# Scattering expert outputs in the expert stage, plain reads in the combine, and alternating array halves in an encoder

## The chip, the core and the metric

The kernel runs on one core of a Trainium2 chip. The core has a matrix engine (TensorE, "PE" in the rows), a vector engine (VectorE, "DVE"), an engine for functions (ScalarE, "ACT"), a general one (GpSimd, "POOL") and a queue engine (SyncE, "SP"), which run their own instruction streams and wait for each other on semaphores. Transfers between the device memory and the on-chip memory run on 16 DMA engines; SyncE issues the plain ones, GpSimd the indexed ones (rows picked or placed by a list of row numbers). The metric is the device time of one launch in microseconds.

## The reference, cut to what matters

The input is 64 images of 49 tokens (3136 tokens of width 192). The chain is: patch embedding, latent attention, a routed mixture of 128 experts, a four-layer encoder with two softmaxes per head, and a second mixture of 8 experts. Two parts matter here. The routed mixture, with x the 3136 x 192 tokens:

```
sig = sigmoid(x @ Wg.T);  topk_idx = top_k(sig + e_bias, 6);  w = sig[topk_idx] / sum * 2.5
for each expert e: up to CAP = 192 of its (token, weight) pairs, the rest dropped
yb  = (silu(xb @ Wg_e) * (xb @ Wu_e)) @ Wd_e         # xb: the tokens of the slots, 192 x 192
routed[token] += w * yb[slot];   h = layernorm(x + routed + shared(x))
```

and the attention of each of the four encoder layers, with 12 heads of 16:

```
s1 = 1 - cos(c, c) + eye;  p1 = softmax(s1);  s2 = q k / 4;  p2 = softmax(s2)
ctx = (0.5 p1 + 0.5 p2) @ v;  x = layernorm(ctx @ Wo + bo + x);  then an MLP and a layernorm
```

All of it is float32.

## The kernel before

The work is a row of blocks, one after another, each ended by a barrier of all engines. Tokens are taken in 32 turns of two images, 98 rows each (`PAIR = 98`, `TURNS = 32`). In every block each engine has its own loop over turns, written by hand with its semaphore waits; the order of the code is the order on the engine.

**Router** (`block_router_and_shared_expert`). SP loads the weights and clears a list `slot_token` in device memory, one 32-bit number for each of the 128 x 192 slots. Each turn DVE finds the six experts of every token and the slot in each (tile `into`); GpSimd writes the token number into `slot_token` with six indexed DMAs (L619), waits until they have landed, and only then lets DVE overwrite `into`. DVE also keeps the six slot numbers of each token in `keep_rows` (L600), and the six weights in `keep_w`.

**Routed experts** (`block_routed_experts`). 64 pairs of experts. GpSimd gathers the token rows of a pair with three indexed DMAs of 128 rows (L683). PE transposes them (L695), multiplies with the up weights (L710, L715) and the down weights (L726, L735, L739); ACT copies the result into `ex_ys`, first a third (L773), then the rest (L778). SP streams the weights (two buffers) and stores `ex_ys` into `slot_out`, in slot order, with one DMA for each pair (L651). The shape of the down products matters for the prediction: L735 writes 128 output partitions, L739 writes 64, first for one expert of the pair into the lower half, then for the other into the upper half, and so on in turn.

**Combine** (`block_combine`). For each turn GpSimd copies the row numbers, gathers the six expert rows of each of 98 tokens from `slot_out` with six indexed DMAs (L866), and in between computes the reciprocal root of the layernorm (L871). DVE adds the six rows with their weights in a chain of six operations (L915), takes mean and variance (L917 to L922), waits for GpSimd's root, and writes the normed rows `xn` (L925). PE transposes `xn` (L900), ACT copies the transpose and the rows out (L889, L891) and then fetches the weights of the next turn (L887), for which DVE waits. Two buffers of gathered rows (`cb_G`) let GpSimd run two turns ahead at most. SP loads the first layer's weights of the encoder.

**Encoder** (`block_bert`). Each layer has an attention over 32 turns, run as a pipeline with up to three turns in hand, and an MLP over 8 groups of four turns. Within a turn of the attention PE does, in this order: the projections c, q, k (L1057), the norms of c (L1095), half of the values, the transposes of the probabilities `P` of the turn before (L1106, 12 products), the scores of q and k (L1069 into `ba_p` from `ba_kd`), the context products (L1124, 12 products), the rest of the values, a transpose (L1133), the scores of c (L1069 from `ba_cd`), and the output projection (L1147). The two images of a turn lie in the two halves of 64 output partitions (for L1069 and L1124) or of 64 input partitions (L1106). In all three the loop over the images (`for im`) is the outer one, so that all products of one half stand before those of the other:

```
for im in range(2):
    for i in range(NI):
        mm = pe.matmul(p["p2"][64 * im:64 * im + 64, i * 32:(i + 1) * 32], ...)
```

Around them: ACT takes the exponential of the scores of c (L1346), GpSimd multiplies it (L1394), DVE normalises it and adds the two into `P` (L1232), then makes `kd` (L1238), and GpSimd makes `cd` (L1403, L1406), for which the next scores of c wait.

Of the kernel before, what the change touches and what calls it, by code (L numbers as in the profile page):

```python
# [15 lines left out]
F32 = mybir.dt.float32  # L16
I32 = mybir.dt.uint32
ALU = mybir.AluOpType
# [16 lines left out]
EXPERTS, TOPK, CAP, INTER = 128, 6, 192, 464  # L35
FC = 116
# [420 lines left out]
def block_router_and_shared_expert(nc, d, keep):  # L457

    with ExitStack() as ctx:
# [9 lines left out]
        tokens = ctx.enter_context(nc.sbuf_tensor("rt_tokens", [PAIR, TURNS], I32))  # L469
        token = ctx.enter_context(nc.sbuf_tensor("rt_token", [PAIR, 1], I32))  # L470
        zeros = ctx.enter_context(nc.sbuf_tensor("rt_zeros", [128, SCOLS], I32))
# [3 lines left out]
            "row2 code wsel s8 w6 none into rows token landed kept g_ps u_ps sg inter out_ps Y", setup="imm weights start zeros cleared scattered")  # L475
        loads = [(b["wg"], d["wg"]), (b["ebias"], d["e_bias"]), (b["before"], d["before"]), (b["ones"], d["ones"]), (b["slot0"], d["slot0"]), (b["shift"], d["shift"]), (b["wsg"], d["wsg"]),
                 (b["wsu"], d["wsu"]), (b["wsd"], d["wsd"]), (tokens, d["token"])]
# [54 lines left out]
        def _(dve):  # L532
            dve.memset(zeros[:], 0).then_inc(s["zeros"], 1)
# [4 lines left out]
            with dve.Fori(2, TURNS + 2) as n:  # L538
# [61 lines left out]
                dve.tensor_scalar(keep["rows"][:, t, :], b["s8"][:], -1.0, 0.0, ALU.add, ALU.max).then_inc(s["rows"], 1)  # L600
# [4 lines left out]
        def _(pool):  # L605
            pool.sem_inc(s["imm"], 1)
            pool.wait_ge(s["weights"], 16 * len(loads))
            pool.wait_ge(s["cleared"], 16)
            with pool.Fori(2, TURNS + 2) as n:
                m, t = n - 1, n - 2  # L610
                pool.tensor_copy(token[:], tokens[:, bass.ds(t, 1)]).then_inc(s["token"], 1)
# [5 lines left out]
                pool.wait_ge(s["token"], n)  # L617
                for k in range(TOPK):
                    pool.indirect_dma_start(d["slot_token_rows"], bass.IndirectOffsetOnAxis(ap=into[:, k:k + 1], axis=0), token[:], None,  # L619
                                            bounds_check=ROWS - 1, oob_is_err=False).then_inc(s["scattered"], 16)  # L620
# [5 lines left out]
def block_routed_experts(nc, d, keep):  # L626

    with ExitStack() as ctx:
        b = buffers(ctx, nc, "ex", wgu=(128, 4, WGU), wdn=(128, 4, NF * WIDTH), xe=(128, 2, 3, 256), xT=(128, 2, 2, 2, CAP),
                    sg=(FC, NF, CAP), inter=(FC, 4, NF, CAP), ys=(128, 2, 3, WIDTH))  # L630
        ids = ctx.enter_context(nc.sbuf_tensor("ex_ids", [128, SCOLS], I32))
        p = banks(ctx, nc, "ex", gu=2048, pT=1024, y=1024)
        s = signals(ctx, nc, "ex", "x_ps xT gu0 gu1 gu2 gu3 sg0 sg1 sg2 sg3 in0 in1 in2 in3 y0_ps y1_ps ys0 ys1", dma="st0 st1",
                    setup="imm ids xe0 xe1 wg0 wg1 wg2 wg3 wd0 wd1")
        gu, sg, inter = (tuple(s[f"{n}{f}"] for f in range(NF)) for n in ("gu", "sg", "in"))
        wg, wd, xe, stored = (s["wg0"], s["wg1"], s["wg2"], s["wg3"]), (s["wd0"], s["wd1"]), (s["xe0"], s["xe1"]), (s["st0"], s["st1"])
# [4 lines left out]
        def _(sp):  # L641
# [11 lines left out]
            sp.dma_start(ids[:], d["slot_token"]).then_inc(s["ids"], 16)  # L653
# [4 lines left out]
            with sp.Fori(0, PAIRS // 2 - 1) as j:  # L658
                for u in range(2):
# [8 lines left out]
                    store(i, u)  # L668
            store(PAIRS - 2, 0)
            store(PAIRS - 1, 1)  # L670
            for u in range(2):
                sp.wait_ge(stored[u], 16 * (PAIRS // 2 + 1))

        @block.gpsimd
        def _(pool):
            pool.sem_inc(s["imm"], 1)
            pool.wait_ge(s["ids"], 16)

            for i in range(PAIRS):
                if i > 1:  # L680
                    pool.wait_ge(s["x_ps"], i)
                for c in range(3):
                    pool.indirect_dma_start(b["xe"][:, i % 2, c, :], None, d["x_flat"], bass.IndirectOffsetOnAxis(ap=ids[:, 3 * i + c:3 * i + c + 1], axis=0),  # L683
                                            bounds_check=TOKENS - 1, oob_is_err=False).then_inc(xe[i % 2], 16)

# [75 lines left out]
        def _(act):  # L761
# [34 lines left out]
        def _(dve):  # L796
# [15 lines left out]

            turned(0, 0)
# [21 lines left out]
def block_combine(nc, d, keep, w):  # L835

    with ExitStack() as ctx:
        b = buffers(ctx, nc, "cb", G=(PAIR, 2, TOPK, WIDTH), w6=(PAIR, TOPK), a=(PAIR, TOPK, WIDTH), st=(PAIR, 6), mv=(PAIR, 2),
# [1098 lines left out]
```

## Time and profile before

| | |
|---|---|
| median of 3 runs | 4992.44 us (4988.48 to 4997.32) |
| the profiled execution | 4993.49 us, its span 4991.7 us |
| granted TensorE clock, mean | 0.85 |
| PE busy | 4066.9 us (81%) |
| weight load of PE busy | 3358.2 us (67%) |
| DVE busy | 2310.0 us (46%) |
| GpSimd busy | 1932.1 us (39%) |
| ACT busy | 1782.9 us (36%) |
| DMA: plain queue, indexed queue | 14.9% and 4.8% of 16 engines' span |

The busy shares are means over the whole span, while the blocks have different limits, so they must be read by stage. A granted clock of 1.0 is 2.4 GHz, one of 0.5 is 1.2 GHz; values between are mixtures over the stretch. In a row of the trace the time in brackets is how long the engine sat idle before the instruction, with what ended that wait.

### The profile page before, as it was taken

The numbers are of one execution on the slowest core, as the hardware profiler recorded it, in microseconds if no ns is written. First come the engines' busy times: TensorE is split into PE (matmuls) and PEld (weight loads), VectorE is DVE, ScalarE is ACT, GpSimd is POOL, SyncE is SP. The second block draws the span as 40 slices with busy tenths as digits, with TensorE's granted clock in tenths as the row PEclk, the third lists the DMA queues.
The fourth block names the chain that finished last, engine by engine and source line by source line (L and its number), as shares of the span: only waits on it lengthen the run. The fifth ranks groups of instructions, "written<-read, shape, count | busy, mean of one in ns | idle before, by whom it ended". The sixth has DMA issues, their size and how long they took to land. (4 is left out here: it accounts for less than half of the span.)

```text
span 4991.7 us, 95674 instructions
## 1 busy us (share of the span) xinstructions
PE 4066.9 (81%) x32090; PEld 3358.2 (67%) x32090; DVE 2310.0 (46%) x5962; ACT 1782.9 (36%) x4771; POOL 1932.1 (39%) x2093
## 2 busy tenths in 40 slices
PE   7999799699999980049989899889989899877880
PEld 6777699688888870037767677667767677656880
DVE  6888467322222223346652566336652566334113
ACT  4555344222222210025542455335542455321330
POOL 0111255422222227745553555335553455421116
PEclk9999799899999995567779778887779778886995
DMA  1000000266666642200000000000000000012552
GB/s 45 24 25 25 26 0 0 87 209 209 210 208 209 209 156 64 47 18 0 0 3 5 11 0 0 8 11 0 0 1 7 11 0 0 0 53 88 171 169 67
DMA packets 113904, 296.66 MB, mean 59 GB/s; under 512 B 31946, under 2 KB 55530, under 8 KB 113714
## 3 DMA queue, kind: packets, MB, share of 16 engines
q1 hardware_dynamic: 83458, 243.82, 14.9%
q0 software_dynamic: 30384, 52.05, 4.8%
q8 instruction: 34, 0.56, 0.0%
q14 instruction: 28, 0.23, 0.0%
HBM read 262.29 MB, written 33.48 MB: 59 GB/s over the span
## 5 line engine op out<-in xcount | busy, mean ns | idle before, releaser
L806 DVE TENSOR_TENSOR ex_inter<-ex_gu,ex_sg 116x192 f32<-116x192 f32 x512 | 150.5, 352 | 683.9 <-ACT ex_sg L767 683.9
L683 POOL DMA_INDIRECT ex_xe<-x_rows,ex_ids x192 | 191.6, 998 | 684.7 <-PE ex_pT L695 631.9
L710 PE MATMUL ex_gu<-ex_xT,ex_wgu 128*116 128x192 f32 x2048 | 368.0, 333 | 15.3 <-DVE ex_xT L800 13.1
L710 PEld LDWEIGHTS ex_gu<-ex_xT,ex_wgu 128*116 128x116 f32 x2048 | 329.0, 181 | 51.8 <-issue 50.8
L767 ACT ACTIVATE ex_sg<-ex_gu 116x192 f32<-116x192 f32 x512 | 127.8, 336 | 513.2 <-PE ex_gu L715 513.2
L1406 POOL TENSOR_TENSOR ba_cd<-ba_cT,ba_own 96x588 f32<-96x588 f32 x256 | 293.6, 1167 | 10.0
L1157 PE MATMUL ba_p<-keep_XT,lw_wi 97*128 (+3 forms) x768 | 269.0, 506 | 2.1 <-issue 1.6
L1179 PE MATMUL ba_p<-lw_wo,bf_h 128*98 128x192 f32 x1536 | 256.9, 327 | 11.9 <-ACT keep_XT L1372 11.9
L1394 POOL TENSOR_TENSOR ba_E<-ba_E,ba_eye 128x588 f32<-128x588 f32 x128 | 186.5, 1457 | 204.6 <-ACT ba_E L1346 204.6
L900 PE MATMUL cb_p<-keep_ident,cb_xn 98*96 98x98 f32 x64 | 17.9, 383 | 302.6 <-DVE cb_xn L925 302.6
L1179 PEld LDWEIGHTS ba_p<-lw_wo,bf_h 128*98 128x98 f32 x1536 | 247.4, 165 | 18.7 <-issue 18.1
L1124 PEld LDWEIGHTS ba_p<-ba_V,ba_PT 128*64 128x64 f32 x3072 | 228.8, 176 | 36.9 <-issue 19.4
L866 POOL DMA_INDIRECT cb_G<-slot_out,cb_rows x192 | 202.0, 1052 | 81.0 <-issue 51.1
L1367 ACT ACTIVATE bf_h<-ba_p 128x392 f32<-128x392 f32 x192 | 95.5, 497 | 378.4 <-PE ba_p L1157 378.4
L1124 PE MATMUL ba_p<-ba_V,ba_PT 128*64 128x32 f32 x3072 | 225.0, 254 | 4.5 <-ACT ba_PT L1333 4.5
L1269 DVE TENSOR_TENSOR bf_y<-ba_p,bf_hb 98x192 f32<-98x192 f32 x128 | 45.8, 358 | 385.4 <-PE ba_p L1179 385.4
L1069 PE MATMUL ba_p<-ba_kd,ba_qT 96*64 96x294 f32 x1024 | 183.1, 476 | 50.2 <-issue 23.8
L1157 PEld LDWEIGHTS ba_p<-keep_XT,lw_wi 96*128 96x128 f32 (+1 forms) x768 | 149.1, 196 | 107.7 <-issue 12.8
L1069 PE MATMUL ba_p<-ba_cd,ba_cT 96*64 96x294 f32 x1024 | 218.2, 558 | 3.6 <-issue 3.6
L900 PEld LDWEIGHTS cb_p<-keep_ident,cb_xn 98*96 98x96 f32 x64 | 7.6, 173 | 313.0 <-issue 313.0
L619 POOL DMA_INDIRECT slot_token<-rt_token,rt_into x192 | 187.7, 978 | 75.8 <-issue 75.8
L945 POOL TENSOR_TENSOR ba_rstd<-ba_ve,keep_half 98x1 f32<-98x1 f32 x128 | 139.8, 1092 | 197.3 <-DVE ba_ve L1226 197.3
(302 smaller groups left out, 9957.7 us busy)
## 6 DMA issues: line engine op xcount, KB each, us to landing
ex_wgu<-wgu SPq DMA_DIRECT2D x128, 696.0 KB, 5.6
ex_wdn<-wdn SPq DMA_DIRECT2D x64, 768.0 KB, 4.7
mx_cur<-wa SPq DMA_DIRECT2D x57, 675.0 KB, 4.1
slot_out<-ex_ys SPq DMA_DIRECT2D x64, 288.0 KB, 4.8
la_xp<-xp SPq DMA_DIRECT2D x32, 294.0 KB, 2.8
moe_out<-mx_ob SPq DMA_DIRECT2D x57, 96.0 KB, 4.0
mx_w<-w SPq DMA_DIRECT2D x1, 4608.0 KB, 14.7
slot_token<-rt_token,rt_into POOLq DMA_INDIRECT x192, 2.1
```

The lines of the kernel that those rows point to most:

```text
L619: pool.indirect_dma_start(d["slot_token_rows"], bass.IndirectOffsetOnAxis(ap=into[:, k:k + 1], axis=0), token[:], None, bounds_check=ROWS ...
L683: pool.indirect_dma_start(b["xe"][:, i % 2, c, :], None, d["x_flat"], bass.IndirectOffsetOnAxis(ap=ids[:, 3 * i + c:3 * i + c + 1], axis=0 ...
L710: pe.matmul(bank[half][f], w[:, at:at + FC], x[:, 0, :], start=half == 0, stop=False)
L806: dve.tensor_tensor(b["inter"][:, at, f, :], p["gu"][0:FC, 512 * f + CAP:512 * f + 2 * CAP], b["sg"][:, f, :], ALU.mult).then_inc(inter[f], 1)
L866: pool.indirect_dma_start(b["G"][:, u, k, :], None, d["slot_out_rows"], bass.IndirectOffsetOnAxis(ap=rows[:, u, k:k + 1], axis=0), bounds_ ...
L945: pool.tensor_tensor(b["rstd"][:], b["ve"][:], keep["half"][:], ALU.pow).then_inc(s["rstd"], 1)
L1069: mm = pe.matmul(ps[64 * im:64 * im + 64, 512 * a:512 * a + NI * PATCHES], left[:, a, PATCHES * im:PATCHES * im + SLOT], right[:, a, :, PA ...
L1124: mm = pe.matmul(p["p2"][64 * im:64 * im + 64, i * 32:(i + 1) * 32], b["PT"][:, im, i, :], b["V"][:, im, i, :, :].rearrange("p a d -> p (a ...
L1157: mm = pe.matmul(h_bank[j][:, 0:GCOLS], w["wi"][0:K, c, j * 128:(j + 1) * 128], keep["XT"][0:K, c, cols], start=c == 0, stop=c == 1)
L1179: mm = pe.matmul(p["p67"][0:PAIR, 512 * (r % 2):512 * (r % 2) + WIDTH], f["h"][:, j, r * PAIR:(r + 1) * PAIR], w["wo2"][:, j, :], start=j ...
L1394: pool.tensor_tensor(E1, E1, b["eye"][:].unsqueeze(1).to_broadcast([128, HEADS, PATCHES]), ALU.mult).then_inc(s["E1x"], 1)
L1406: ins = pool.tensor_tensor(b["cd"][:, a], b["cT"][:, a, 0:PAIR].unsqueeze(1).to_broadcast([HALF, NI, PAIR]), b["own"][:].unsqueeze(2).to_b ...
```

## The change

- `slot_token` becomes `slot_mark`: instead of the token number GpSimd writes 8 x token + rank (the place 0 to 5 among the six experts of that token). It is not cleared with zeros but filled from a table `spare`, in which unused slots point at rank 7 of tokens spread over the list. DVE derives the token numbers with one shift at the start of the expert stage.
- A new buffer in device memory, `pair_out`, has eight rows of 192 for each token. During the router SP clears it with 32 plain DMAs, one for each turn.
- In the expert stage GpSimd writes each pair's results straight to `pair_out[token][rank]` with three indexed DMAs of 128 rows, two pairs behind its gathers; a count that it sends on (`sent`) frees the buffer for ACT. SP's store is gone.
- In the combine SP reads the six rows of 98 tokens as one plain DMA for each turn, four turns ahead, and GpSimd keeps only the root. DVE's loop has four turns in its body instead of two. `keep_rows` and its DVE operation in the router are gone.
- In the encoder the two loops of L1069, L1106 and L1124 are exchanged, so that consecutive products alternate between the two halves of the array.

```diff
@@ router @@
+            sp.dma_start(d["slot_mark"], d["spare"]).then_inc(s["marked"], 16)
             sp.wait_ge(s["zeros"], 1)
-            sp.dma_start(d["slot_token"], zeros[:]).then_inc(s["cleared"], 16)
-            sp.wait_ge(s["cleared"], 16)
+            with sp.Fori(0, TURNS) as t:
+                sp.dma_start(d["pair_out"][t], zeros[:].to_broadcast([PAIR, RANKS, WIDTH])).then_inc(s["cleared"], 16)
+            sp.wait_ge(s["marked"], 16)
+            sp.wait_ge(s["cleared"], 16 * TURNS)
...
-                dve.tensor_scalar(keep["rows"][:, t, :], b["s8"][:], -1.0, 0.0, ALU.add, ALU.max).then_inc(s["rows"], 1)
...
-            pool.wait_ge(s["cleared"], 16)
+            pool.wait_ge(s["marked"], 16)
             with pool.Fori(2, TURNS + 2) as n:
                 m, t = n - 1, n - 2
-                pool.tensor_copy(token[:], tokens[:, bass.ds(t, 1)]).then_inc(s["token"], 1)
+                pool.tensor_copy(mark[:].unsqueeze(1), marks[:, bass.ds(t, 1), :]).then_inc(s["mark"], 1)
@@ experts @@
-            def store(i, u):
-                sp.wait_ge(s["imm"], 1)
-                sp.wait_ge(s["ys1"], i + 2)
-                sp.dma_start(d["slot_out"][:, bass.ds(3 * i, 3), :], b["ys"][:, u]).then_inc(stored[u], 16)
...
+            def landed(i):
+                pool.wait_ge(stored[i % 2], 48 * (i // 2 + 1))
+                pool.sem_inc(sent[i % 2], 1)
+
+            def scatter(i):
+                pool.wait_ge(s["ys1"], i + 2)
+                for c in range(3):
+                    pool.indirect_dma_start(d["pair_out_rows"], bass.IndirectOffsetOnAxis(ap=marks[:, 3 * i + c:3 * i + c + 1], axis=0), b["ys"][:, i % 2, c, :], None,
+                                            bounds_check=TOKENS * RANKS - 1, oob_is_err=False).then_inc(stored[i % 2], 16)
...
             for i in range(PAIRS):
...
+                if i > 2:
+                    landed(i - 3)
+                if i > 1:
+                    scatter(i - 2)
...
-                act.wait_ge(stored[u], 16 * (j + 1))
+                act.wait_ge(sent[u], j + 1)
...
+            dve.wait_ge(s["marks"], 16)
+            dve.tensor_scalar(ids[:], marks[:], RANKS.bit_length() - 1, None, ALU.logical_shift_right).then_inc(s["ids"], 1)
@@ combine @@
+            def load(t, u):
+                sp.dma_start(b["G"][:, u], d["pair_out"][t, :, 0:TOPK, :]).then_inc(got[u], 16)
+
+            for u in range(AHEAD):
+                load(u, u)
...
+            with sp.Fori(1, TURNS // AHEAD) as i:
+                for u in range(AHEAD):
+                    t = AHEAD * i + u
+                    sp.wait_ge(s["imm"], 1)
+                    sp.wait_ge(s["a5"], t - AHEAD + 2)
+                    load(t, u)
...
+            with pool.Fori(2, TURNS + 2) as n:
                 pool.wait_ge(s["ve"], n)
                 pool.tensor_tensor(b["rstd"][:], b["ve"][:], keep["half"][:], ALU.pow).then_inc(s["rstd"], 1)
@@ encoder @@
-                for im in range(2):
-                    for a in range(2):
+                for a in range(2):
+                    for im in range(2):
                         mm = pe.matmul(ps[64 * im:64 * im + 64, 512 * a:512 * a + NI * PATCHES], left[:, a, PATCHES * im:PATCHES * im + SLOT],
...
-                    for im in range(2):
-                        rows = slice(64 * im, 64 * im + 64)
-                        for i in range(NI):
+                    for i in range(NI):
+                        for im in range(2):
+                            rows = slice(64 * im, 64 * im + 64)
                             mm = pe.transpose(p["p45"][:, 512 * im + i * SLOT:512 * im + (i + 1) * SLOT], b["P"][rows, i, :, :].rearrange("p a r -> p (a r)"),
...
-                    for im in range(2):
-                        for i in range(NI):
+                    for i in range(NI):
+                        for im in range(2):
                             mm = pe.matmul(p["p2"][64 * im:64 * im + 64, i * 32:(i + 1) * 32],
```

GpSimd's queue in the expert stage and at its end, before; `ex_xe` is the gathered token rows (L683), `cb_rows` and `cb_G` belong to the combine:

```order
L683 DMA ex_xe<-x_rows,ex_ids 128x256 x192
L628 UNCONDITIONAL_BRANCH
L628 ISA
L853 UNCONDITIONAL_BRANCH
L862 COPY cb_rows<-keep_rows 98x8
L866 DMA cb_G<-slot_out,cb_rows 98x192 x6
L862 COPY cb_rows<-keep_rows 98x8
L866 DMA cb_G<-slot_out,cb_rows 98x192 x6
```

Here the gathers stood alone in the queue, and each turn of the combine had six indexed DMAs. The same engine's queue at the start of the expert stage, after; `pair_out` is the new buffer, L679 the scatter, L686 the gather:

```order
L686 DMA ex_xe<-x_rows,ex_ids 128x256 x9
L679 DMA pair_out<-ex_ys,ex_marks 25088x192 x3
L686 DMA ex_xe<-x_rows,ex_ids 128x256 x3
L679 DMA pair_out<-ex_ys,ex_marks 25088x192 x3
L686 DMA ex_xe<-x_rows,ex_ids 128x256 x3
```

Each group of three gathers now stands behind three scatters, which wait for ACT's last copy of an earlier pair. GpSimd's queue at the end of the expert stage and in the combine, after:

```order
L686 DMA ex_xe<-x_rows,ex_ids 128x256 x3
L679 DMA pair_out<-ex_ys,ex_marks 25088x192 x9
L631 UNCONDITIONAL_BRANCH
L631 ISA
L878 UNCONDITIONAL_BRANCH
L881 UNCONDITIONAL_BRANCH
L883 TENSOR_TENSOR cb_rstd<-cb_ve,keep_half 98x1
```

The last scatters stand at the very end of the stage, and in the combine's loop GpSimd has a single operation left. SP's queue in the combine, after (`lw_` names are weights of the encoder):

```order
L863 DMA cb_G<-pair_out 98x1152 x4
L869 DMA lw_wq<-bwq 97x384
L869 DMA lw_wk<-bwk 97x384
L869 DMA lw_wc<-bwc 97x384
L869 DMA lw_wv<-bwv 97x384
```

The first four reads stand ahead of the weights.

## Rows read from the trace of the kernel before

**Rows 1.** Stages experts and combine: time, busy and count by engine, clock, DMA.

```profile
core 0: us, PE busy (x) PEld busy (x) DVE busy (x) ACT busy (x) POOL busy (x), PEclk, DMA share, GB/s
943.70:1856.60 912.90, 879.19 (x6528) 760.56 (x6528) 205.95 (x576) 180.41 (x640) 191.60 (x192) 0.99 0.65 204
1856.70:2183.70 327.00, 17.86 (x64) 7.55 (x64) 114.82 (x320) 25.35 (x96) 225.12 (x256) 0.50 0.23 52
```

**Rows 2.** Groups of the page: line, count | busy us, mean ns | idle before it.

```profile
L866 POOL DMA_INDIRECT cb_G<-slot_out,cb_rows x192 | 202.0, 1052 | 81.0 <-issue 51.1
```

**Rows 3.** Timeline, last turns of the combine: start us, us, engine, instruction [idle before].

```profile
2163.82 0.38 DVE L925 TENSOR_SCALAR cb_xn<-cb_a,cb_mv,cb_rstd 98x192 f32<-98x192 f32 x1 [3.60 <-POOL cb_rstd L871]
...
2166.17 0.42 DVE L915 SCALAR_TENSOR_TENSOR cb_a<-cb_G,cb_w,keep_Y 98x192 f32<-98x192 f32 x1 [1.97 <-ACT cb_w L887]
...
2170.40 0.38 DVE L925 TENSOR_SCALAR cb_xn<-cb_a,cb_mv,cb_rstd 98x192 f32<-98x192 f32 x1 [0.67 <-POOL cb_rstd L871]
```

**Rows 4.** Timeline, seam between experts and combine.

```profile
1851.24 0.49 ACT L778 ACTIVATE ex_ys<-ex_y 128x384 f32<-128x384 f32 x1 [2.44 <-PE ex_y L739]
1856.69 0.27 SPq L850 DMA_DIRECT2D lw_wq<-bwq  x1
...
1870.16 0.42 DVE L915 SCALAR_TENSOR_TENSOR cb_a<-cb_G,cb_w,keep_Y 98x192 f32<-98x192 f32 x1 [21.93 <-DMA cb_G<-slot_out,cb_rows]
```

**Rows 5.** DMA issues: count, KB each, median us from issue to landing.

```profile
slot_token<-rt_token,rt_into POOLq DMA_INDIRECT x192, 2.1
ex_xe<-x_rows,ex_ids POOLq DMA_INDIRECT x192, 4.0
```

**Rows 6.** Timeline, one pair of experts.

```profile
981.48 0.49 ACT L778 ACTIVATE ex_ys<-ex_y 128x384 f32<-128x384 f32 x1 [2.35 <-PE ex_y L739]
...
985.58 0.88 PE L695 MATMUL ex_pT<-keep_ident,ex_xe 128*128 128x128 f32 x6
```

**Rows 7.** Timeline, GpSimd in one turn of the router.

```profile
707.98 0.19 POOL L614 COPY keep_w<-rt_w 98x6 f32 x1 [0.75 <-DVE rt_hit L592]
```

**Rows 8.** Groups of products on PE, as in rows 2.

```profile
L735 PE MATMUL ex_y<-ex_wdn,ex_inter 116*128 116x192 f32 x512 | 100.2, 339 | 0.0
L739 PE MATMUL ex_y<-ex_wdn,ex_inter 116*64 116x192 f32 x1024 | 97.3, 332 | 0.0
L1124 PE MATMUL ba_p<-ba_V,ba_PT 128*64 128x32 f32 x3072 | 225.0, 254 | 4.5 <-ACT ba_PT L1333 4.5
L1106 PE MATMUL ba_p<-keep_ident,ba_P 64*128 64x64 f32 x1536 | 99.2, 235 | 59.8 <-DVE ba_P L1232 59.8
```

**Rows 9.** Timeline, two turns of the attention, around the scores of c.

```profile
2320.79 2.29 POOL L1406 TENSOR_TENSOR ba_cd<-ba_cT,ba_own 96x588 f32<-96x588 f32 x2
2321.25 2.31 PE L1124 MATMUL ba_p<-ba_V,ba_PT 128*64 128x32 f32 x24
...
2324.86 2.24 PE L1069 MATMUL ba_p<-ba_cd,ba_cT 96*64 96x294 f32 x8
...
2334.54 2.29 POOL L1406 TENSOR_TENSOR ba_cd<-ba_cT,ba_own 96x588 f32<-96x588 f32 x2
2334.80 1.33 PE L1124 MATMUL ba_p<-ba_V,ba_PT 128*64 128x32 f32 x24
...
2336.94 1.24 PE L1069 MATMUL ba_p<-ba_cd,ba_cT 96*64 96x294 f32 x8
```

**Rows 10.** Stretches of 0.12 us in one L1124 group: PE busy, products in flight.

```profile
2335.06:2335.18 0.12, 0.12 (x6) 1.00 0.00 0
2335.37:2335.49 0.12, 0.12 (x9) 1.00 0.00 0
```

**Rows 11.** Timeline, two starts of the scores of c.

```profile
2438.09 0.48 PE L1069 MATMUL ba_p<-ba_cd,ba_cT 96*64 96x294 f32 x2
...
2765.31 0.77 PE L1069 MATMUL ba_p<-ba_cd,ba_cT 96*64 96x294 f32 x2 [1.20 <-issue]
```

**Rows 12.** From each of these starts to the next such start, columns as rows 1.

```profile
2438.10:2448.70 10.60, 9.05 (x91) 6.89 (x91) 7.97 (x16) 6.86 (x22) 6.85 (x9) 1.00 0.00 0
2765.30:2780.70 15.40, 14.38 (x84) 10.91 (x84) 7.36 (x12) 6.64 (x19) 4.77 (x5) 0.50 0.06 24
```

More of the change, by code:

```diff
@@ L35 @@
 EXPERTS, TOPK, CAP, INTER = 128, 6, 192, 464
+RANKS = 8
 FC = 116
@@ L474, in block_router_and_shared_expert @@
             ctx, nc, "rt", "xs logits sig choice top8 top6 left mask pos_ps pos run wm sm rs rs25 sel far row "
-            "row2 code wsel s8 w6 none into rows token landed kept g_ps u_ps sg inter out_ps Y", setup="imm weights start zeros cleared scattered")
+            "row2 code wsel s8 w6 none into mark landed kept g_ps u_ps sg inter out_ps Y", setup="imm weights start zeros marked cleared scattered")
         loads = [(b["wg"], d["wg"]), (b["ebias"], d["e_bias"]), (b["before"], d["before"]), (b["ones"], d["ones"]), (b["slot0"], d["slot0"]), (b["shift"], d["shift"]), (b["wsg"], d["wsg"]),
-                 (b["wsu"], d["wsu"]), (b["wsd"], d["wsd"]), (tokens, d["token"])]
+                 (b["wsu"], d["wsu"]), (b["wsd"], d["wsd"]), (marks, d["mark"])]
         block = ctx.enter_context(nc.Block())
@@ L855, in _ @@
             pool.sem_inc(s["imm"], 1)
-            def gather(i, u):
-                pool.wait_ge(s["imm"], 1)
-                if not isinstance(i, int):
-                    pool.wait_ge(s["a5"], 2 * i + u - 2)
-                pool.tensor_copy(rows[:, u], keep["rows"][:, bass.ds(2 * i + u - 2, 1), :].rearrange("p o k -> p (o k)")).then_inc(taken[u], 1)
-                for k in range(TOPK):
-                    pool.wait_ge(s["imm"], 1)
-                    pool.wait_ge(taken[u], i)
-                    pool.indirect_dma_start(b["G"][:, u, k, :], None, d["slot_out_rows"], bass.IndirectOffsetOnAxis(ap=rows[:, u, k:k + 1], axis=0),
-                                            bounds_check=ROWS - 1, oob_is_err=False).then_inc(got[u], 16)
-            def rstd(n):
+            with pool.Fori(2, TURNS + 2) as n:
                 pool.wait_ge(s["ve"], n)
                 pool.tensor_tensor(b["rstd"][:], b["ve"][:], keep["half"][:], ALU.pow).then_inc(s["rstd"], 1)
-            gather(1, 0)
-            gather(1, 1)
-            with pool.Fori(2, TURNS // 2 + 1) as i:
-                for u in range(2):
-                    rstd(2 * i + u - 2)
-                    gather(i, u)
-            rstd(TURNS)
-            rstd(TURNS + 1)
         @block.scalar
@@ L904, in _ @@
         def _(dve):
-            with dve.Fori(1, TURNS // 2 + 1) as i:
-                for u in range(2):
-                    n = 2 * i + u
+            with dve.Fori(0, TURNS // AHEAD) as i:
+                for u in range(AHEAD):
+                    n = AHEAD * i + u + 2
                     t = n - 2
                     dve.wait_ge(s["w6"], n)
-                    dve.wait_ge(got[u], 16 * TOPK * i)
+                    dve.wait_ge(s["imm"], 1)
+                    dve.wait_ge(got[u], 16 * i + 16)
                     for k in range(TOPK):
@@ L1858, in constants @@
     token = np.arange(PAIR)[:, None] + PAIR * np.arange(TURNS)[None, :]
+    mark = RANKS * token[:, :, None] + np.arange(TOPK)[None, None, :]
+    spare = RANKS * (np.arange(128 * SCOLS).reshape(SCOLS, 128).T % TOKENS) + RANKS - 1
     return {
```

53 lines of the change are left out of this document (26 added, 27 removed).

## The prediction

> **What bounds the kernel now.** I read the busy time by stage first, then the timeline of one turn in each stage the change touches, then the groups of products, then the times to landing. The expert stage lasts 912.9 us and PE is busy for 879.2 of them [rows 1]: PE bounds it, with DMA at 0.65 and GpSimd at 191.6 us. The combine lasts 327.0 us, PE is busy for 17.9 and GpSimd for 225.1 [rows 1]: the 192 gathers take 202.0 us and 81.0 us go between them [rows 2], 283 of 327. In an ordinary turn DVE waits 3.60 us for GpSimd's root, because the six gathers stand ahead of it; in the last turn, which has no gathers to issue, it waits 0.67 [rows 3]. In the encoder's attention PE is limited by different things in different turns. With the clock granted at 1.00 a turn takes 10.60 us, of which PE is busy 9.05; with it at 0.50 the turn takes 15.40, PE busy 14.38 [rows 12], measured between starts such as those of [rows 11]. The time depends on where the clock falls, and whether the context products are on the path must be read turn by turn [rows 9].
>
> **Combine.** The last turn is a turn of the new kind: xn at 2163.82, the next at 2170.40, 6.58 us apart [rows 3]. It holds the chain that stays: transpose, ACT's copies and weights (DVE idle 1.97 for them), six additions, mean and variance, root. From first addition to xn it is 2170.40 - 2166.17 = 4.23. Before, the first addition is at 1870.16 [rows 4] and the last xn at 2170.40: 300.2 us. After: 31 x 6.58 + 4.23 = 208.2. Difference -92.0. The reads (98 rows of six times 768 bytes) go four turns ahead, 26 us, against 4.0 us to landing for the gathers of the experts [rows 5], so they are hidden; if they were not, the turn would wait for them, as DVE did at the start. The stage's start: SP issues at 1856.69 and the first addition comes 13.5 us later, after six gathers at 1.05 + 0.3 us each and their landing [rows 2, 4]. Now one plain read stands first in SP's queue; with 3.6 us for it (just under the gathers' 4.0) the start gains 9.9. Bounds: 2 us to landing gains 11.5, 8 us gains 5.5. Sum of the combine: -101.9, ends -90 and -104 (the lower if each turn costs 0.3 more through the loops).
>
> **Expert stage.** Removed from SP: 64 stores. Added on GpSimd: 192 scatters; the price of one is not in the trace, bounded by the gathers, 1.05 + 0.3 us of queue time [rows 2], and by the 4.0 us of landing; I take 1.3 us each. A pair takes 912.9 / 64 = 14.3 us, its six indexed DMAs 7.8, so GpSimd has room. What the scatters delay are the gathers behind them. ACT's last copy ends at 981.97 [rows 6]; then 0.5 to wake, 3.9 for three scatters, 3.9 for three gathers, and 4.0 - 1.0 to land: 993.3. The rows are wanted by the transposes one pair after the one at 985.58 [rows 6], at 999.9. Slack 6.6 us: no cost; if landing took 6.6 us more, each further us would be paid in 62 pairs. The buffer `ex_ys` is freed after those gathers, wanted a pair and a half later: no cost. DMA share 0.65 rises with three times as many, smaller writes, and stays under 1. The added wait at the head, one shift on DVE before the first gather, is +0.4. The tail is on the path: the last copy ends at 1851.73 [rows 4] and the next block began at 1856.69; the scatters need 0.5 + 3.9 + 3.0 = 7.4 us and the barrier some 0.7, so it begins at about 1859.8: +3.1 (ends +1 and +6). Sum: +3.5.
>
> **Router.** DVE loses a small operation beside PE's work: 0. The clearing moves 32 x 98 x 8 x 192 x 4 = 19.3 MB. The expert stage moves 204 GB/s at a share of 0.65, so 314 GB/s when full [rows 1]: 61 us, or 95 at 204. It runs beside about six turns. In each of these the number lists of GpSimd land later than 2.1 us [rows 5], and GpSimd waits for them in its queue; the next thing it waits for came 0.75 us later [rows 7]. If landing rises to the 4.0 of a busy queue, that is 1.9 - 0.75 = 1.15 in six turns, +7; nothing if the turns' cold start absorbs it; +25 if it rises to 7. I take +3.
>
> **Context products (L1124).** They take 225.0 / 128 = 1.76 us a turn [rows 8], a mixture of 1.33 at full clock and 2.31 at half [rows 9]: 44% of the turns at half. The outer loop keeps one half of the array for twelve of the 24 records. In the stretch of 0.12 us inside one half 6 are in flight; where the program passes to the other half it is 9 [rows 10]: there records of both halves run together. L739 shows what full alternation gives: eight products in 97.3 / 64 = 1.52 us, 0.19 each, against 100.2 / 64 / 4 = 0.39 for the four full ones of L735, both with 192 columns [rows 8]. With some 7 of the 24 records already at twice the pace, and 0.22 us of run-out, 1.33 - 0.22 = 17 p + 3.5 p gives p = 0.054; all 24 at half of p are 0.65, so 0.46 is the most and I take 0.40; at half clock the same gives 0.83 and I take 0.75. Ends: 0 and those two.
> What of it counts depends on what is late next. In the turn at half clock GpSimd's `cd` is ready at 2323.08 and the scores of c start at 2324.86, 1.78 later, PE working without a gap: 0.75 counts. In the other `cd` is ready at 2336.83 and the scores start at 2336.94 [rows 9]: 0.1 counts, for GpSimd is next. 56 x 0.75 + 72 x 0.1 = 49 us.
> The Trainium skill ("TensorE: Matmul & The Clock Gate", Part 3: Packing small matmuls) says that a weight load overlaps running products only when its row group differs. Here all context products use the same 128 rows, so by that rule this term would be nil; rows 10 speak against it.
>
> **Scores (L1069) and transposes (L1106).** Before the change the four products of the scores take 1.24 us at full clock [rows 9]: 1.24 / 4 / 294 = 1.05 ns a column. The alternating L739 has 0.19 / 192 = 0.99, the undivided L735 2.04. With two products in each half the queue already runs both together: 0, ends 0 and -0.1 a group. The transposes are 99.2 / 128 = 0.78 us a turn [rows 8]; the work behind them, the scores of q and k, waits by the code for `kd`, which DVE makes only after the same `P`; I take it that this is longer than the transposes, so they are hidden: 0. Were that cover gone, a third of 0.78 in 128 turns would be 33 us.
>
> **The clock.** Less PE work in a turn could leave the clock low for longer. A turn costs 10.60 at full and 15.40 at half clock [rows 12], 4.8 us for the whole of a turn. A share of half clock higher by 0.01 is 4.8 x 128 x 0.01 = 6 us. The context is not the stretch in which PE idles (the waits ahead of L1106, 59.8 us [rows 8], are), so I take +4, ends -30 and +40.
>
> **Sum.** -101.9 + 3.5 + 3 - 49 + 4 = -140.4. The profiled execution took 4993.49, 1.8 us over its span; 4853. It stood 1 us over the median of 4992.44: 4852.
>
> **Rivals.**
> *The context gains nothing.* For it: reordering already mixes the halves, as it does for the scores; against it: only 3 more in flight where the halves meet [rows 10]. 4852 + 49 - 4 = 4897.
> *The scores are halved too.* For it: only the inner two of four products differ in half; against it: the 1.05 ns. Half of 1.24 or 2.24 us, once a turn on the path, about 0.8 x 128 = 102: 4750. The skill's "TensorEngine Tiling (Array Packing)", Theoretical Speedup, gives up to twice for outputs of at most 64 columns; rows 8 and 9 say that this factor is already there.
> *The clock stays low in the attention (slower than before).* Place: the 128 turns. For it: the clock already falls in 44% of them; against: at half clock PE is busy 14.38 of 15.40 [rows 12], which lets it rise again. Price 4.8 us a turn; it decides from a share of 0.44 + 140 / (4.8 x 128) = 0.67. At 0.8 it costs 0.36 x 4.8 x 128 = 221, less 4: 5069.
> *Gathers late in the expert stage.* PE waits 62 times. For it: they stand behind writes that wait for ACT; against: 6.6 us of slack. At 1 us each: 4914; slower than before from 2.3 us each.
>
> **Chances.** The forecast 0.72, the context nil 0.15, the scores halved 0.03, the clock low 0.05, gathers late 0.05. Range 4812 to 4912: it takes in the nil context and the ends of the start, the tail, the clearing and the clock. A measurement of this kernel tells about 0.2% (10 us) from no change. Faster by more: 0.93 (all but the clock and half of the late gathers), same 0.02, slower 0.05.
>
> **What would show it.** Turns of the combine 6.6 us apart and GpSimd under 25 us busy in it; the first addition about 3.6 us after the stage begins; pairs of experts as long as before; L1124 near 0.9 us at full clock and 1.55 at half; L1069 unchanged a group; attention turns shorter by 0.75 where the context is cold. Wrong if PE waits for `ex_xe` in every pair, if DVE waits for `cb_G` in the combine, if L1124 keeps 225 us, or if far more than 44% of the turns have their context at half clock.

## The result, and the profile after

| | before | after |
|---|---|---|
| median | 4991.78 us, 4 runs (4988.48 to 4997.32) | 4830.19 us, 4 runs (4814.43 to 4847.83) |
| profiled execution, span | 4993.49, 4991.7 | 4824.92, 4823.2 |
| granted TensorE clock, mean | 0.85 | 0.879 |
| written to device memory | 33.5 MB | 52.75 MB |

The ratio is 0.9676, 95% interval 0.9640 to 0.9712. The forecast was 4852, range 4812 to 4912: the time lies 22 us below the forecast and inside the range. The 162 us are not made of the forecast's terms, though. Stage by stage, from the two traces (`into` is the tile of slot numbers in the router, `ex_ys` ACT's last copy of a pair's results, xn the normed rows of a turn; the scores of c are L1069 before and L1073 after, from `ba_cd`):

| stretch (marks in both traces) | before | after | forecast |
|---|---|---|---|
| router, first to last `into` | 340.4 | 346.9 (+6.5) | +3 |
| last `into` to the experts' first transposed rows | 32.7 | 31.7 (-1.0) | +0.4 |
| 64 pairs of experts, each | 13.90 | 13.90 | 0 |
| last `ex_ys` to the first addition | 18.9 | 18.1 (-0.8) | -9.9 + 3.1 |
| combine, first addition to last xn | 300.2 | 242.8 (-57.4) | -92.0 |
| attention, first to last scores of c, four layers | 1543.0 | 1430.7 (-112.3) | -45 |
| all the rest | | -3.5 | 0 |

These make -168.5, the difference of the two spans. The attention gave 67 us more than forecast, the combine, and the seam between it and the experts, 41 us less.

**The combine after.** Timeline of SP's queue (start us, time that the issue held the queue), then DVE's first addition of the fifth turn:

```profile
1874.10 1.66 SPq L863 DMA_DIRECT2D cb_G<-pair_out  x4
...
1877.07 9.62 SPq L869 DMA_DIRECT2D lw_wc<-bwc  x1
...
1892.69 5.88 SPq L869 DMA_DIRECT2D lw_wo<-bwo  x1
...
1899.64 10.73 SPq L869 DMA_DIRECT2D lw_wo<-bwo  x1
1910.43 1.61 SPq L869 DMA_DIRECT2D lw_rows<-brows  x1
1912.44 28.44 SPq L863 DMA_DIRECT2D cb_G<-pair_out  x5
...
1937.68 0.42 DVE L919 SCALAR_TENSOR_TENSOR cb_a<-cb_G,cb_w,keep_Y 98x192 f32<-98x192 f32 x1 [34.79 <-DMA cb_G<-pair_out]
```

Four reads, nine weight loads, then the fifth read, 37 us after the fourth. Turns are 6.57 to 6.82 us apart, as the last turn of [rows 3] had said, but one interval is 39.5. GpSimd's 225.1 us of [rows 1] have become 17.6. The fifth read was late twice: it was issued at 1912.44, about 8 us after the fifth turn was due (DVE stood idle from 1902.89, and 1.97 of that is usual), and it took 25 us to land where the first had taken 3.85. For most of this time the DMA engines were nearly idle (windows, columns as in rows 1, one before the late read was issued and one while it was waited for; only from 1912 to 1920, when this read and the next three were issued, was the share 0.89):

```profile
1885.00:1895.00 10.00, 0.56 (x2) 0.24 (x2) 6.54 (x18) 0.79 (x3) 0.56 (x1) 0.50 0.07 25
1924.00:1933.00 9.00, 0.00 (x0) 0.00 (x0) 0.00 (x0) 0.00 (x0) 0.00 (x0) 0.50 0.06 26
```

A share of 0.06 to 0.07 is one engine of 16 (1 / 16 = 0.0625). In the first stretch the trace has single packets of 1536 bytes, 66 ns each, and from 1906.97 to 1933.56 the 97 packets of `lw_wi`, 6144 bytes and 235 ns each, again nearly all of them one behind another. The fifth read stood behind these: of its 14 completions in the trace 13 come between 1916.27 and 1917.82, and the last at 1937.54. So the late issue alone would have cost some 12 us, and about 20 more were the wait for the one engine that still had weights ahead of the read. The Trainium skill ("DMA: Bandwidth & Descriptors", Why a DMA increments its semaphore by 16 and not by 1) says that a plain DMA is split over the largest number of engines up to 16 that divides the outer dimension of both its sides. That gives one engine for the five loads of 97 partitions, a prime, and 14 for a read of 98 rows; the trace agrees, with packets one at a time and 14 completions.

In the kernel before, the same loads already held SP's queue, and nobody waited behind them:

```profile
1857.74 6.99 SPq L850 DMA_DIRECT2D lw_wc<-bwc  x1
1864.77 6.87 SPq L850 DMA_DIRECT2D lw_wv<-bwv  x1
1871.68 6.85 SPq L850 DMA_DIRECT2D lw_wo<-bwo  x1
...
1879.85 12.67 SPq L850 DMA_DIRECT2D lw_wo<-bwo  x1
```

Two of these four issues are of tiles with 97 partitions; the two named `lw_wo` have 96 and 128, and come behind loads of 97.

**The seam.** Timeline from ACT's last copy to the first addition:

```profile
1859.83 0.49 ACT L790 ACTIVATE ex_ys<-ex_y 128x384 f32<-128x384 f32 x1 [2.44 <-PE ex_y L751]
1861.12 0.98 POOL L679 DMA_INDIRECT pair_out<-ex_ys,ex_marks  x1 [4.96 <-ACT ex_ys L790]
...
1863.69 0.98 POOL L679 DMA_INDIRECT pair_out<-ex_ys,ex_marks  x1 [0.31 <-issue]
1874.10 1.66 SPq L863 DMA_DIRECT2D cb_G<-pair_out  x4
...
1877.95 0.42 DVE L919 SCALAR_TENSOR_TENSOR cb_a<-cb_G,cb_w,keep_Y 98x192 f32<-98x192 f32 x1 [21.14 <-DMA cb_G<-pair_out]
```

The first read needs 3.85 us, as forecast (3.6). But it is issued 13.8 us after the copy's end, against 5.0 in [rows 4] and 8.1 in the forecast. The last scatter had landed by 1866.04. GpSimd's next record in the trace is the drain with which it leaves a block: 1866.14 to 1871.82, 5.68 us.

**The router.** GpSimd in the second turn, before and then after: the wait for its number lists to land, which after the change happens beside the clearing.

```profile
595.70 0.22 POOL L611 COPY rt_token<-rt_tokens 98x1 uint32 x1 [1.64 <-DMA slot_token<-rt_token,rt_into]
```

```profile
604.07 0.19 POOL L614 COPY rt_mark<-rt_marks 98x6 uint32 x1 [6.62 <-DMA slot_mark<-rt_mark,rt_into]
```

**The attention.** Windows of the four layers, before and then after (columns as in rows 1; the clock stands behind the five busy times):

```profile
2200.50:2584.90 384.40, 351.33 (x2783) 273.13 (x2782) 250.37 (x492) 208.43 (x647) 217.91 (x243) 0.78 0.00 0
...
3898.50:4284.80 386.30, 353.84 (x2782) 274.78 (x2782) 249.82 (x491) 208.61 (x647) 217.94 (x243) 0.78 0.00 1
```

```profile
2147.10:2495.50 348.40, 288.95 (x2783) 218.11 (x2782) 253.00 (x493) 210.96 (x647) 220.56 (x244) 0.91 0.00 0
2677.00:3035.30 358.30, 304.76 (x2785) 230.18 (x2784) 252.93 (x493) 211.06 (x647) 220.34 (x244) 0.86 0.00 1
3213.90:3571.20 357.30, 303.77 (x2784) 229.98 (x2784) 252.10 (x492) 210.94 (x647) 220.48 (x244) 0.86 0.00 1
3749.80:4116.50 366.70, 319.10 (x2784) 242.51 (x2784) 251.57 (x492) 210.68 (x647) 219.27 (x243) 0.81 0.00 1
```

With two levels, 1.0 and 0.5, a mean clock of 0.78 is a share of half clock of 0.44; after, the share is 0.28 over the four. Before, all layers are alike; after, the faster a layer is, the less half clock it has, down to 348 us at 0.91. The mean turn went from 12.44 to 11.54 us. The groups that answer to rows 8, and two turns, one at full clock and one whose context and scores run at half:

```profile
L1128 PE MATMUL ba_p<-ba_V,ba_PT 128*64 128x32 f32 x3072 | 141.5, 247 | 4.5 <-ACT ba_PT L1337 4.5
L1110 PE MATMUL ba_p<-keep_ident,ba_P 64*128 64x64 f32 x1536 | 78.3, 236 | 86.1 <-DVE ba_P L1236 86.1
```

```profile
2401.24 0.59 PE L1110 MATMUL ba_p<-keep_ident,ba_P 64*128 64x64 f32 x12 [0.99 <-DVE ba_P L1236]
2403.38 0.87 PE L1128 MATMUL ba_p<-ba_V,ba_PT 128*64 128x32 f32 x24
2405.55 1.23 PE L1073 MATMUL ba_p<-ba_cd,ba_cT 96*64 96x294 f32 x8 [0.45 <-issue]
2411.99 0.59 PE L1110 MATMUL ba_p<-keep_ident,ba_P 64*128 64x64 f32 x12 [0.98 <-DVE ba_P L1236]
2414.27 1.50 PE L1128 MATMUL ba_p<-ba_V,ba_PT 128*64 128x32 f32 x24
2417.07 2.23 PE L1073 MATMUL ba_p<-ba_cd,ba_cT 96*64 96x294 f32 x8
```

The context products went from 1.33 to 0.87 us at full clock and from 2.31 to 1.50 at half (forecast 0.9 and 1.55); the scores of c are as before [rows 9]; a transposes group at full clock is 0.59 in place of 0.74 to 0.77. The turn at full clock has not become shorter: 2401.24 to 2411.99 is 10.75, before 10.60 [rows 12].

And the clock falls, at 2413.96, behind the stretch in which PE waited 0.98 us for `P`. Most falls stand there: in the encoder, between the first and the last scores of c, the granted clock falls 62 times before the change, 53 of them after a turn's transposes have started and before the context products behind them have ended. After the change it is 42 of 49.

### The profile page after: what moved, and what is told of

Same layout as the page of the kernel before. It is cut to its first block and busy times, and to the rows that moved or that the text cites. A ratio compares the mean times of both kernels' runs of the same rounds, so it can differ in the third digit from the quotient of the medians.

```text
span 4823.2 us, 95464 instructions
## 1 busy us (share of the span) xinstructions
PE 3874.9 (80%) x32090; PEld 3181.8 (66%) x32090; DVE 2315.4 (48%) x5931; ACT 1790.9 (37%) x4771; POOL 1927.4 (40%) x2061
## 3 DMA queue, kind: packets, MB, share of 16 engines
HBM read 262.45 MB, written 52.75 MB: 65 GB/s over the span
## 5 line engine op out<-in xcount | busy, mean ns | idle before, releaser
L722 PE MATMUL ex_gu<-ex_xT,ex_wgu 128*116 128x192 f32 x2048 | 367.9, 333 | 15.4 <-DVE ex_xT L812 13.2
L679 POOL DMA_INDIRECT pair_out<-ex_ys,ex_marks x192 | 193.2, 1006 | 457.8 <-ACT ex_ys L790 416.6
L1183 PEld LDWEIGHTS ba_p<-lw_wo,bf_h 128*98 128x98 f32 x1536 | 247.4, 165 | 18.7 <-issue 18.1
L1073 PE MATMUL ba_p<-ba_kd,ba_qT 96*64 96x294 f32 x1024 | 175.3, 461 | 67.3 <-issue 47.3
L686 POOL DMA_INDIRECT ex_xe<-x_rows,ex_ids x192 | 195.4, 1018 | 74.3 <-issue 57.9
L1073 PE MATMUL ba_p<-ba_cd,ba_cT 96*64 96x294 f32 x1024 | 191.3, 500 | 35.9 <-issue 35.9
L622 POOL DMA_INDIRECT slot_mark<-rt_mark,rt_into x192 | 187.3, 975 | 76.4 <-issue 76.4
L1407 POOL TENSOR_TENSOR ba_cT<-ba_c,ba_rn 96x196 f32<-96x196 f32 x128 | 76.5, 598 | 314.5 <-DVE ba_kd L1242 314.5
L727 PE MATMUL ex_gu<-ex_xT,ex_wgu 64*116 64x192 f32 x2048 | 199.8, 334 | 0.0
L1242 DVE TENSOR_TENSOR ba_kd<-ba_kT,ba_own 96x588 f32<-96x588 f32 (+1 forms) x256 | 158.5, 658 | 71.7 <-ACT ba_kT L1322 71.5
```

The lines of the kernel that those rows point to most:

```text
L622: pool.indirect_dma_start(d["slot_mark_rows"], bass.IndirectOffsetOnAxis(ap=into[:, k:k + 1], axis=0), mark[:, k:k + 1], None, bounds_chec ...
L679: pool.indirect_dma_start(d["pair_out_rows"], bass.IndirectOffsetOnAxis(ap=marks[:, 3 * i + c:3 * i + c + 1], axis=0), b["ys"][:, i % 2, c ...
L722: pe.matmul(bank[half][f], w[:, at:at + FC], x[:, 0, :], start=half == 0, stop=False)
L727: mm = pe.matmul(bank[half][f], w[rows, at:at + FC], x[rows, 1, :], start=False, stop=half == 1)
L1073: mm = pe.matmul(ps[64 * im:64 * im + 64, 512 * a:512 * a + NI * PATCHES], left[:, a, PATCHES * im:PATCHES * im + SLOT], right[:, a, :, PA ...
L1183: mm = pe.matmul(p["p67"][0:PAIR, 512 * (r % 2):512 * (r % 2) + WIDTH], f["h"][:, j, r * PAIR:(r + 1) * PAIR], w["wo2"][:, j, :], start=j ...
```

## The experiments

All ratios are to runs of the kernel before on the same chip.

**The change without its encoder part.**

```diff
-                for a in range(2):
-                    for im in range(2):
+                for im in range(2):
+                    for a in range(2):
...
```

> The changed kernel with the three encoder loops as before; the rest of the change stays. In the changed kernel the attention of the four layers came out 112 us shorter than before, the other parts together 53 to 56. Theory 1 (the exchanged loops alone shorten the attention, the clock's part included): about 4992 - 55 = 4937, the attention back at 385 to 386 us for each layer from its first to its last scores of c, and at half clock for 0.44 of it. Theory 2 (part of the attention's gain comes from elsewhere, as from another phase in which the encoder is entered): below 4915, with layers under 375 us.

It took 4935.24 us against 4995.24, ratio 0.9890 (0.9869 to 0.9912); the attention's layers at 386.1, 382.7, 386.2 and 382.7. This is theory 1: the encoder's loops are worth some 102 of the 162 us, the rest of the change 60.

**One loop alone, on the kernel before.** The context (L1124), the transposes (L1106), the scores (L1069):

```diff
-                    for im in range(2):
-                        for i in range(NI):
+                    for i in range(NI):
+                        for im in range(2):
                             mm = pe.matmul(p["p2"][64 * im:64 * im + 64, i * 32:(i + 1) * 32],
```

> The kernel before with L1124 alone exchanged. The prediction's term: -49, so 4943, with the share of half clock in the attention at 0.44 or a little above. Theory 1 (the context products carry the clock's gain too): about -112, 4880, share of half clock near 0.28. Theory 2 (the clock is moved by another of the three loops): 4943 and a share of 0.44; L1124 near 0.87 us at full and 1.5 at half clock in either case.

The context alone: 4934.61, ratio 0.9898 (0.9869 to 0.9928), 61 us. Between the two theories: layers of 366 to 373 us,

```profile
2206.80:2572.90 366.10, 321.98 (x2783) 245.87 (x2782) 251.82 (x493) 210.41 (x647) 219.72 (x244) 0.82 0.00 0
3303.80:3676.60 372.80, 331.90 (x2784) 254.04 (x2785) 250.59 (x491) 210.31 (x647) 219.21 (x243) 0.80 0.00 1
```

that is a share of 0.38, down from 0.44. A straight line through the 124 turns gives a turn of 10.94 + 3.48 x share before and 10.71 + 3.26 x share here: at the old share of 0.446 that is 0.33 us a turn, 41 us by the products themselves, and 3.26 x 0.067 x 124 = 27 us by the clock. This split is an estimate: the line is drawn through mixed turns, and the few turns wholly at full clock do not get shorter (median 10.63 before, 10.76 here).

> The kernel before with L1106 alone exchanged. The prediction's term: 0, so 4992, at the most -33 (4959). Theory 1 (the context carries everything): 4992 within 10. Theory 2 (the transposes, which stand right behind the stretch in which PE idles, move the clock): 4940 or less, share of half clock in the attention well under 0.44.

The transposes alone: 4987.28, ratio 0.9987 (0.9972 to 1.0001). This can't be told from the forecast's zero, though the group fell from 99.2 to 77.4 us busy: the transposes were hidden by other work, as the prediction took it.

> The kernel before with L1069 alone exchanged. The prediction's term: 0, 4992 within 10, and L1069 at 1.24 and 2.24 us for the scores of c. The rival (the scores too get closer or move the clock): at least 15 us less, with a share of half clock in the attention under 0.42.

The scores alone: 4988.74, ratio 0.9990 (0.9972 to 1.0007), L1069 of c at 1.23 us at full clock, layers at 383 to 386: not told from zero.

**Two loops together.** The context with the transposes, and with the scores.

> The kernel before with L1124 and L1106 exchanged, L1069 as it was. Alone the context products gave 61 us, the transposes 8, the scores 6.5; all three within the whole change some 102 (161.6 less the 60 of the rest). Theory 1 (the terms add): 4995 - 61 - 8 = 4926, share of half clock in the attention near 0.37. Theory 2 (the gain that is more than the sum comes from the transposes once the context is short): 4905 or less, share under 0.33.

4926.34, ratio 0.9864 (0.9836 to 0.9892). That is what adding the two would give (4926), but the transposes' 8 us is too small to be told from nothing.

> The kernel before with L1124 and L1069 exchanged, L1106 as it was. Theory 1 (the terms add): 4995 - 61 - 6.5 = 4928. Theory 2 (the gain that is more than the sum comes from the scores once the context is short): 4905 or less, share of half clock in the attention under 0.33, L1069 of c still at 1.23 us at full clock.

4895.19, ratio 0.9791 (0.9756 to 0.9827), apart from the intervals of the context alone and of the context with the transposes. The scores' exchange, worth nothing by itself, brings some 35 to 40 us once the context is exchanged, with the share at 0.32 and L1069 unchanged at full clock. It works through the clock; why fewer turns fall to half clock is not settled.

**The filler.** Two more products on PE, whose result nobody reads, ahead of the first half of the values, so that PE does them where it would wait for `P`:

```diff
                     pe.wait_ge(s["V"], A - 1)
+                    if B is not None:
+                        for _ in range(2):
+                            pe.matmul(p["p3"][:, WIDTH:2 * WIDTH], b["xs"][0:HALF, 0, :], w["wv"][0:HALF, 0, :], start=True, stop=True)
                     values(0)
```

> The changed kernel with two more products of 192 columns (results not used) on PE in each attention turn, between the norms and the first half of the values, where PE waits 0.98 us for the probabilities at full clock; they take some 0.8 us at full clock, 1.3 to 1.5 at half. Theory 1 (the clock falls because PE stands still in this stretch; less standing still keeps it up): the share of half clock in the attention falls from 0.28 to under 0.1, turns near 10.7, up to 124 x (11.54 - 10.70) = 104 us less, 4730 to 4770. Theory 2 (the clock does not go by this stretch): the share stays at 0.28 or above, and the fillers cost what is uncovered at half clock, some 0.5 to 1 us in 30 to 40% of the turns: 20 to 50 us more.

In the changed kernel: 4736.07 against 4995.12, ratio 0.9480 (0.9462 to 0.9497), 94 us below the changed kernel, from more work. Windows of the first two layers, and PE in one turn:

```profile
2148.50:2488.80 340.30, 292.74 (x2907) 223.86 (x2906) 253.89 (x492) 210.36 (x647) 222.67 (x243) 0.96 0.00 0
2668.30:3004.20 335.90, 286.51 (x2908) 219.50 (x2909) 253.35 (x491) 210.24 (x647) 222.95 (x243) 0.99 0.00 1
```

```profile
2300.20 0.81 PE L1103 MATMUL ba_p<-lw_wv,ba_xs 96*128 96x192 f32 x4
2300.85 0.49 PE L1068 MATMUL ba_p<-lw_wv,ba_xs 96*128 96x192 f32 x2
2301.67 0.59 PE L1113 MATMUL ba_p<-keep_ident,ba_P 64*128 64x64 f32 x12 [0.34 <-DVE ba_P L1239]
```

The wait of 0.98 us is 0.34 and the share of half clock 0.04. Of the 124 turns 119 are wholly at full clock, and their median is 10.76. Between the first and the last scores of c the clock falls 9 times, never in the stretch named above. The four runs lie within 9 us, where those of the changed kernel spread over 33, with mean clocks from 0.872 in the slowest to 0.885 in the fastest: that spread was the clock's too.

> The kernel before with nothing changed but the same two products of 192 columns in each attention turn (results not used). Theory 1 (standing still ahead of the transposes lets the clock fall, and the exchanged loops gained mainly by the turns that they brought back to full clock or made cheaper at half): share of half clock from 0.446 to under 0.1, turns near 10.8, 124 x (12.44 - 10.8) = 203 us less, about 4792, less than the encoder part of the change gives. Theory 2 (the filler keeps the clock up only with the exchanged loops): share above 0.3, at most 60 us less, or more time than before.

In the kernel before: 4823.97 against 4993.05, ratio 0.9656 (0.9627 to 0.9686). Two fillers on the old kernel gain 169 us, more than the three exchanged loops (102) and as much as the whole change. It is 32 us above the 4792 expected: the clock falls only 6 times, again never in that stretch, but the share is still 0.11.

```profile
2199.90:2547.20 347.30, 318.88 (x2907) 248.50 (x2906) 253.58 (x492) 210.03 (x647) 221.50 (x243) 0.94 0.00 0
```

With the fillers in, the exchanged loops are worth 4824 - (4736 + 60) = 28 us, no longer 102. Turns wholly at full clock take 10.75 us with the old loops and 10.76 with the exchanged ones, so there the turn has another bound.

**The weights of the combine spread out.**

```diff
-            for to, src in loads:
-                sp.dma_start(to, src).then_inc(s["first_w"], 16)
-            with sp.Fori(1, TURNS // AHEAD) as i:
+            beside = {1: loads[0:2], 2: loads[2:4], 3: loads[4:6], 4: loads[6:7], 5: loads[7:8], 6: loads[8:9]}
+            for i in range(1, TURNS // AHEAD):
                 for u in range(AHEAD):
...
+                for to, src in beside.get(i, ()):
+                    sp.dma_start(to, src).then_inc(s["first_w"], 16)
```

> The changed kernel with the nine weight loads of the combine issued one or two at a time behind each four reads, in place of all nine behind the first four. Theory 1 (the reads of turn 5 and later stand in SP's queue behind the slow weight loads, which cost the one interval of 39.5 us between two xn where the others take 6.57 to 6.77): every interval under 7 us, the combine from first addition to last xn 243 - 33 = 210 us, about 33 us less in all, 4797 to 4802. Theory 2 (the reads are late because the memory or the DMA engines are busy with the weights, whoever issues first): the wait is only split up, less than 10 us gained.

In this kernel the loop of the engine around the reads is also written out turn by turn. It took 4804.47, ratio 0.9628 (0.9604 to 0.9651). The times alone say little, since the clock spreads them; the trace says it: all intervals 6.56 to 6.81, first addition to last xn 210.0 in place of 242.8. The nine loads now hold SP's queue for 0.26 to 1.14 us each. The bytes are the same and the order is another. The run moves both waits at once, the late issue and the one engine, so their shares of the 33 us rest on the trace of the changed kernel.

**The last pair of experts without scatters.**

```diff
             landed(PAIRS - 2)
-            scatter(PAIRS - 1)
-            landed(PAIRS - 1)
...
+            sp.wait_ge(s["ys1"], PAIRS + 1)
+            sp.dma_start(d["last"], b["ys"][:, 1]).then_inc(s["last"], 16)
+            sp.wait_ge(s["last"], 16)
```

> The changed kernel, but the results of the last pair of experts are written by SP to a buffer of their own with one plain DMA, and the three scatters of that pair are left out, so that their rows are missing in the output. In the changed kernel GpSimd's drain at the end of the block takes 5.68 us after its last scatter has landed, and the combine's first read is issued 13.8 us after the end of ACT's last copy (5.0 before). Theory 1 (a drain of GpSimd is slow right after indexed DMAs, and with the last pair it stands on the path): the drain falls beside the last products, and the first read is issued 5 to 7 us after that copy. Theory 2 (the delay is in the barrier and the start of the next block, whoever comes last): 10 us or more.

This kernel leaves out the scatters of the last pair, so their rows are missing from its output. It ran once, in 4835.31 us, which lies inside the spread of the changed kernel's runs and tells nothing; the trace of its seam does:

```profile
1859.45 0.49 ACT L791 ACTIVATE ex_ys<-ex_y 128x384 f32<-128x384 f32 x1 [2.44 <-PE ex_y L752]
1859.96 0.33 SPq L667 DMA_DIRECT2D last<-ex_ys  x1
1864.94 1.66 SPq L864 DMA_DIRECT2D cb_G<-pair_out  x4
```

5.0 us from the copy's end to the first read, as before the change. GpSimd's drain still takes 5.44 us, from 1857.23, beside the last products. This is theory 1.

**The clearing moved to the embedding block (on top of the spread weights), and all together.**

```diff
             with sp.Fori(2, TURNS) as n:
                 load(n + 1)
                 store(n)
+                clear(n - 2)
```

> As the run with the spread weight loads, and the clearing of pair_out moved from the router into the embedding block, one turn's clear in each of its turns. Theory 1 (the router is 6.5 us longer because its first turns share the DMA with the clearing): the router from first to last into at 340 to 341 us, the embedding block longer by less than 3 us, so 4 to 6 us less than with the spread alone, about 4794. Theory 2 (the router is longer for another reason, as the six columns of marks that GpSimd copies): 346 to 347 us stay.

With the clearing moved: 4801.62, ratio 0.9596 (0.9563 to 0.9628), too near the run with the spread alone (4804.47) to tell 5 us. The traces tell it: the router takes 339.6 us, with the clearing in it 345.9, and begins its products at the same time (569.5 and 569.7): nothing is paid in the block before.

> The changed kernel with the spread weight loads, the clearing in the embedding block and the two filler products. If the three gains add: 4736 - 32 - 7 = 4697, share of half clock in the attention under 0.08. Rival (one is paid for by another, as the spread loads by a worse clock): 4720 or more.

With the fillers as well: 4699.83 against 4993.05, ratio 0.9415 (0.9389 to 0.9441), four runs within 2 us; 130 us below the changed kernel and 3 above what adding the gains had given.

## Why the prediction came out as it did

**Held.** The turn of the combine (6.58 forecast, 6.57 to 6.82). The first read (3.6 forecast, 3.85). The experts' pairs, 13.90 before and after, with 384 indexed DMAs where there were 192. The context products' own times (0.9 and 1.55 forecast, 0.87 and 1.50 measured). By the rule of the Trainium skill that the prediction named ("TensorE: Matmul & The Clock Gate", Part 3: Packing small matmuls) their gain would have been nil; here the measurement goes against it, 1.33 to 0.87 us at full clock with the same 128 rows in use. What of them counts is near too, 49 forecast and 41 by the estimate from the line. The part of it at full clock, 72 turns at 0.1, did not show: such turns are not shorter.

**Failed: "so they are hidden" (the reads).** The step asked how long a read takes, and how far ahead it goes, and not what stands between the fourth and the fifth, in SP's queue and on the DMA engines. Before, the same nine loads stood in that queue and nobody waited for them, for the gathers went through GpSimd's. The trace before had the times for which they held it, 6.85 to 12.67 us. The step cost 33 us, as the spread loads gave back: some 12 by the late issue and about 20 by the one DMA engine that the read shared with the weights. "If they were not, the turn would wait for them" named the wait and gave it no price.

**Failed: the clock, +4 forecast.** By the line through the turns the share of half clock gave (0.446 - 0.281) x 3.39 x 124 = 69 us. The step said that less PE work in a turn could leave the clock low for longer, and that the context is not the stretch where PE idles; its most hopeful end was -30. It also priced a share of 0.01 at 6 us, where the line gives 4.2. The filler runs show that the wait ahead of the transposes decides much of it: shortened by 0.64 us a turn, it takes the share from 0.28 to 0.04, and on the old kernel from 0.45 to 0.11, and the falls right behind it are gone. The exchanged loops do not shorten that wait (0.98 before and after), so why they lower the share is only partly shown: the last 35 to 40 us need context and scores together, and the transposes' part is too small to tell. A possible reading, not tested, is that a turn at half clock now ends sooner and fuller, so that fewer turns follow at half.

**Mis-sized: the tail, +3.1.** From the copy's end to the first read 8.8 us more than before. The scatters' queue time was as forecast; the drain of 5.68 us behind them was not in the sum, since in the kernel before GpSimd was long done at this place.

**Mis-sized: the router, +3.** +6.5. The mechanism was right. The lists landed later than the 4.0 of the forecast (a wait of 6.62 against 1.64), but in three turns and not six: 15.0, 15.0 and 14.5 us against 13.6, 10.9 and 10.9. The four turns behind them were 0.4 to 0.9 us shorter than before.

**The scores and transposes at 0.** Each alone agrees. As a part of the whole the scores' zero was wrong, through the clock: what a term is worth alone is not what it is worth in the sum.

So 44 us of loss that were not foreseen in the combine, the seam and the router stand against 67 of gain in the attention. That the total came within 22 us of the forecast was luck: two misses of opposite sign met.

## What to carry to other kernels

When work moves from one queue to another, write down what stands in the new queue between its items, how long each of those holds it, and whether one of them sits on a single DMA engine that the next item needs too. Where TensorE works in turns with a short wait in each, read the granted clock turn by turn, and try a product that nobody needs in the wait before shortening the rest: a turn of 15.4 us at half clock hides every gain of tenths. A term that is zero alone may not be zero beside another when both act on the clock.

## What the runs showed of the hardware that I had not expected

- GpSimd's drain at the end of a block takes 5.4 to 5.7 us when indexed DMAs came just before, even with all of them landed (5.37 also in the router, in both kernels). At the end of the combine it took 6.06 us before, with gathers there, and 0.52 after, with none.
- Five weight tiles of 97 partitions, 1.2 MB in all, keep one DMA engine of 16 busy for 48 us (388 packets of 66 ns and 97 of 235 ns, at a share of 0.06 to 0.07). Issues behind them are held in SP's queue for 6 to 11 us each, and a read that uses that engine too lands 20 us after its other parts.
- Two added products of 0.8 us a turn make the kernel 94 us faster, and its runs agree within 9 us in place of 33.
